# The bias of a graph product added by the matrix engine as a one-row product, where the vector engine added it before

**Trace summary.** How to read it: one execution, slowest core, us unless ns; L and a number is a source line. 1 busy time by engine, 2 the same in 40 slices (tenths; PEclk the granted TensorE clock), 3 DMA queues, 4 the chain that set the end, 5 groups by cost and what they waited for, 6 DMA issues and landing times.

```text
span 1300.4 us, 17108 instructions
## 1 busy us (share of the span) xinstructions
PE 1009.1 (78%) x5052; PEld 666.3 (51%) x5052; DVE 906.7 (70%) x2732; ACT 400.3 (31%) x1543; POOL 907.1 (70%) x900
## 2 busy tenths in 40 slices
PE   6147887775587988888888898887977788778876
PEld 3033466542355655555655565555655456455554
DVE  7554686389765778877677778877776876777621
ACT  7462261111232322233233332233332233222121
POOL 5576777777777777777777777777777777777200
PEclk9569998987787989898889989989888899888876
DMA  8876566765666666666666666666666656666210
GB/s 180 212 228 191 158 183 192 199 185 156 177 179 172 171 179 177 174 187 182 187 178 180 182 180 178 174 184 187 183 180 179 179 169 185 174 180 173 78 40 14
DMA packets 128227, 222.54 MB, mean 171 GB/s; under 512 B 26058, under 2 KB 86371, under 8 KB 128132
## 3 DMA queue, kind: packets, MB, share of 16 engines
q0 software_dynamic: 54752, 152.23, 41.7%
q1 hardware_dynamic: 73236, 69.18, 18.9%
q10 hardware_dynamic: 144, 0.01, 0.0%
HBM read 188.52 MB, written 32.82 MB: 170 GB/s over the span
## 4 chain that ended last, share of the span: by engine, by line
PE 33%; DVE 31%; issue 10%; POOL 9%; DMA 8%; ACT 8%; SPq 1%; DVEq 0%; ACTq 0%
POOL gath L648 9%; PE bank L1499 9%; ACT region L789 4%; DVE found L1103 4%; PE bank L1478 3%; PE bank L1611 3%; DVE hot L1115 3%; PE bank L1451 3%; DVE hot L1117 2%; DMA gath<-table,cols 2%; DVE match L1102 2%; DMA xn_in<-table 2%; PE bank L1626 2%; DVE match L1101 2%; PE bank L1550 2%
## 5 line engine op out<-in xcount | busy, mean ns | idle before, releaser
L648 POOL DMA_INDIRECT gath<-table,cols x831 | 843.1, 1015 | 263.0 <-issue 246.2
L1499 PE MATMUL bank<-gath,hot 128*64 128x256 f32 x1898 | 285.5, 451 | 162.9 <-DVE hot L1117 162.7
L1499 PEld LDWEIGHTS bank<-gath,hot 128*64 128x64 f32 x1898 | 146.5, 158 | 277.7 <-DVE hot L1117 188.1
L789 ACT ACTIVATE region<-bank,head 125x32 f32<-125x32 f32 x400 | 110.7, 346 | 5.1 <-DVE head L1199 5.1
L1103 DVE TENSOR_REDUCE found<-match 128x14 f32<-128x686 f32 (+1 forms) x119 | 103.2, 867 | 4.1
L789 ACT ACTIVATION_READ_ACCUMULATOR region<-bank,head 125x1 f32 x400 | 99.4, 266 | 0.0
L1101 DVE TENSOR_TENSOR match<-gath,rkey 128x336 f32<-128x336 f32 (+1 forms) x119 | 59.9, 504 | 53.4 <-DMA gath<-table,cols 52.1
L1626 PE MATMUL bank<-region 128*128 128x250 f32 x400 | 97.2, 387 | 0.0
L842 ACT ACTIVATE region<-bank,sb_s 128x250 f32<-128x250 f32 x24 | 11.3, 470 | 270.7 <-PE bank L1666 249.8
L1117 DVE TENSOR_TENSOR hot<-hot,wall 128x512 f32<-128x512 f32 (+1 forms) x120 | 82.9, 690 | 4.1
L1115 DVE TENSOR_TENSOR hot<-iota_w,rel 128x512 f32<-128x512 f32 (+1 forms) x120 | 82.7, 689 | 4.1
(11 more groups left out here) (255 smaller groups left out, 1734.7 us busy)
## 6 DMA issues: line engine op xcount, KB each, us to landing
gath<-table,cols POOLq DMA_INDIRECT x831
agg_dram<-s_out SPq DMA_DIRECT2D x119, 64.0 KB
xn_in<-table SPq DMA_DIRECT2D x25, 250.0 KB
region<-in_x_dram SPq DMA_DIRECT2D x25, 250.0 KB
region<-agg_dram SPq DMA_DIRECT2D x25, 250.0 KB
base_dram<-region SPq DMA_DIRECT2D x25, 250.0 KB
region<-base_dram SPq DMA_DIRECT2D x25, 250.0 KB
out_dram<-region SPq DMA_DIRECT2D x25, 250.0 KB
```

The source lines that it names most:

```text
L648: pool.indirect_dma_start(gath[:, BT * par + i], None, table[0:N, :], bass.IndirectOffsetOnAxis(ap=cols[:, b, i:i + 1], axis=0)).then_inc( ...
L789: last = act.activation(q_e[0:U, s, h * DH:(h + 1) * DH], bank[6][0:U, s * D + h * DH:s * D + (h + 1) * DH], ACT.Exp, bias=head[0:U, 0, i: ...
L1499: last = M(bank[par][WINDOW * h:WINDOW * h + WINDOW, 0:D], hot[:, k % 4, i], gath[:, slot, 0:D], start=(s == (1 if b == h == 0 else 0)), s ...
```

**Timings so far.**

- time, median of 3 runs (lowest to highest): 1301.65 us (1298.13 to 1307.67)
- the profiled execution, its span: 1302.12 us, 1300.4 us
- TensorE, VectorE, GpSimd, ScalarE busy: 1009.1, 906.7, 907.1, 400.3 us
- mean granted clock of TensorE: 0.871 of full speed
- gathers: L648, GpSimd: x831, mean 1015 ns; idle before them 263.0 us, 246.2 of it "issue"
- busy in the 200 us from 700 on: TensorE 169.12, VectorE 151.58, GpSimd 153.34 us
- busy in the 30 us from 1240 on: TensorE 23.99, VectorE 8.38, ScalarE 4.00, GpSimd 0.00 us

**Task.**

```python
xn = _layernorm(x, axis=-1)
x = x + _L0_gnn_ref(xn, ...) + _L0_mix_ref(xn[None], ...)[0]
x = x + _L0_ffn_ref(_layernorm(x, axis=-1)[None], ...)[0]

# _L0_gnn_ref: w = alpha[rel, 0], support = x @ weight
out = segment_sum(w[:, None] * support[col], row)
out = out + segment_sum(w[:, None] * support[row], col)
return out + bias                      # bias: 256 values, the same for every node
```

**Change tried.**

`base` leaves out its second pass, the addition of the broadcast bias, and the wait between the two. `graph_out` follows the two products of each half of a pair by a third that accumulates into the same bank: a row of ones (1 x 125) times the bias (1 x 256). The bias reaches the result through the same addition in `moments` as before. The same tile `gnnb_b` is read, now in its first partition only.

```diff
@@ base (VectorE)
                 for s in range(2):
-                    t.mark(V.scalar_tensor_tensor(base_o[0:U, s], o_n[0:U, s], rbase[0:U, s:s + 1], x_in[0:U, s],
-                                                  ALU.mult, ALU.add))
-                t.settle()
-                V.tensor_tensor(base_o[0:U], base_o[0:U], gnnb_b[0:U].unsqueeze(1).to_broadcast([U, 2, D]),
-                                ALU.add).then_inc(q_base, 1)
+                    ins = V.scalar_tensor_tensor(base_o[0:U, s], o_n[0:U, s], rbase[0:U, s:s + 1], x_in[0:U, s],
+                                                 ALU.mult, ALU.add)
+                ins.then_inc(q_base, 1)
@@ graph_out (TensorE)
                 for s in range(2):
+                    to = bank[banks(job)[1]][0:U, s * D:s * D + D]
                     for k in range(K2):
-                        last_ = M(bank[banks(job)[1]][0:U, s * D:s * D + D], agg_t[:, k, s * U:s * U + U], gnnw_s[:, k],
-                                  start=(k == 0), stop=(k == K2 - 1))
+                        M(to, agg_t[:, k, s * U:s * U + U], gnnw_s[:, k], start=(k == 0), stop=False)
+                    last_ = M(to, ones[0:1, 0:U], gnnb_b[0:1, :], start=False, stop=True)
                 last_.then_inc(f_y, 1)
```

**Outcome.** Slower: a run takes 1.7% more time than it did.

| | before | changed |
|---|---|---|
| median (lowest to highest) | 1304.66 us (1298.13 to 1308.48), 4 runs | 1323.72 us (1320.86 to 1330.93), 4 runs |
| profiled execution, its span | 1302.12 us, 1300.4 us | 1320.86 us, 1319.1 us |
| mean granted clock of TensorE | 0.871 | 0.876 |

The ratio is 1.0167, with a 95% interval of 1.0123 to 1.021: slower, and above the upper end of the forecast range (1314 us).

The account below looks back on a forecast made before the run. It took the loop of gathers to set the pace up to about 1205 us, then TensorE with short vector work to the end. 1301.65 + 3.7 (last two jobs) + 1 (waiting gathers) - 0.5 (VectorE) gave about 1305.8 us, range 1299 to 1314.

Parts of the forecast that it names:

- The price of a one-row product between products of 128 rows: On TensorE in `graph_out`: a one-row product costs about 0.92 us, 1.84 us per job, 46 us in all.
- In the stream nearly all of it should disappear: In the stream of gathers: nearly all of the 46 us of added TensorE work goes into its idle time.
- the 4.55 us of idle time ahead of the sums: TensorE's idle time in the stream, from near 817.6 us to the sums at 822.14 us, put down to VectorE.
- 1 us of cost in the whole stream: Where a gather now and then waits for a sum, a later TensorE may cost another 1 us in all.
- VectorE gets 0.7 us per job back: VectorE loses a 0.69 us pass per job but runs by the gathers' arrival, so only 0 to 1 us counted.
- The strongest way to the other side: Earlier one-hot matrices let sums and gathers run 0.7 us earlier in 15 of 25 jobs: -10.5 us, ending at 1294.8 us.
- The tail: At the kernel's end: the last two jobs' one-row products stand on the chain that ended last, 2 x 1.84 = 3.7 us.
- The sum: For the whole kernel: 1301.65 + 3.7 + 1 - 0.5, about 1305.8 us.

**Why the prediction was wrong.**

The main cause first. The kernel became slower by 1.0167 (18.7 us between the two profiled spans), and 17.0 us of that were lost in the stream of gathers, between job 2 (428 us) and job 14 (870 us), where the job period went from mostly 35.6 us to 37.6 us. The added products did go into idle time of TensorE. But by filling it they moved the half-clock stretch of TensorE: the group of sums right behind them (the second of four in a period) went from 3.0 to 3.7 us in most periods to 1.95 us, which gained nothing, as TensorE stood idle behind it anyway. It then idled 2.57 us instead of 0.92 us ahead of the next group, the third, and that one went from 1.95 us to 3.68 us. Behind it stands the query product, for which VectorE now waits 2.90 us in a period: 34.5 us in all from 440 to 864 us, where it was 4.0 us. With more TensorE work put into that second idle time, in the stream's jobs alone, the group had 1.95 us again and the stretch fell from 451.7 to 441.1 us; with about as much put into the idle time ahead of the group before it instead, it stayed at 450.5 us. As times of the whole kernel these two were 1316.95 us (1308.02 to 1323.87) and 1328.78 us (1325.45 to 1330.81).

Point by point:

- *The price of a one-row product between products of 128 rows, forecast as 0.92 us.* It was 0.77 us: in the changed kernel `graph_out` starts at 526.46 us and the mix product at 529.72 us, 3.26 us where it was 1.72 us before, so 1.54 us per job and not 1.84. If 0.43 us of it are its own time, as for a product of 128 rows, 0.34 us are lost around it. The rows show the engine's weight loads (PEld) idle whenever the number of rows changes:

```profile
1268.05 1.13 PE L1588 MATMUL bank<-gnnw_s,region 128*125 128x256 f32 x4
...
1269.10 0.29 PEld L1589 LDWEIGHTS bank<-gnnb_b,ones 1*125 1x125 f32 x2 [0.34 <-issue]
...
1269.73 0.72 PEld L1588 LDWEIGHTS bank<-gnnw_s,region 128*125 128x125 f32 x4 [0.34 <-issue]
```

  The Trainium skill, "TensorEngine Tiling (Array Packing)", section "Tiling Modes", says that changing the tiling mode drains TensorE. These 0.34 us would fit that if a one-row product runs in another mode than one of 128 rows, but no row here shows the mode, and no run tells a drain from another cause.
- *"In the stream nearly all of it should disappear", by the 4.55 us of idle time ahead of the sums.* The forecast gave the added work 1 us of cost in the whole stream. This is the step that failed: the stream became 17.0 us longer. The work disappeared and its effect did not. The idle time was read as a store to be spent, with the durations behind it taken as fixed. They were not: the row of the forecast itself shows 3.07 us for a group that takes 1.95 us elsewhere, at a granted clock of 0.61 over these 3 us: the clock had been lowered behind the idle time. Doing the 128-row graph products twice in the unchanged kernel, 1.7 us of quite ordinary work in the same idle time, gave the same period (37.5 to 37.7 us) and 1.0134 times the time.
- *The Trainium skill on this.* "TensorE: Matmul & The Clock Gate", section "Part 1: The HAM clock gate", says that the array's clock is halved after idleness and released by activity. The trace agrees in kind: 1.95 us and 3.68 us for the same group of sums, at a granted clock of 1.00 and 0.50. The forecast would have needed it applied to the next idle time and not only to the one being filled.
- *VectorE gets 0.7 us per job back, worth little because VectorE runs by the gathers' arrival.* Right in size (5.35 us instead of 6.07 us between two groups of one-hot matrices), and rightly counted as worth little. In the changed kernel the reason is another one: VectorE does not wait for a gather there, and the gain goes into the wait for the query product, which is 34.5 us in twelve waits against 25.9 us with the vector pass in place and the graph products doubled, 0.7 us more in each. With the pass alone taken away the ratio was 1.002 (0.9985 to 1.0055), so it gave nothing that can be measured and cost nothing either.
- *The strongest way to the other side, -10.5 us by one-hot matrices that VectorE makes earlier.* Did not happen, as that same run shows.
- *The tail, the one-row products of the last two jobs, forecast as +3.7 us.* From job 22 to the end it was 117.0 us before and 121.8 us after, +4.8 us. Three kernels without the one-row products had 117.0, 116.9 and 113.3 us, three with them 121.8, 120.0 and 118.7 us, so 4.4 us more on average, each of one execution. The term was about right in size; its place on the chain was not tried.
- *The sum.* +3.7 and +1 -0.5 gave 1305.8 us; the tail accounts for 4.8 of the 18.7 us, and for the stream, where it had +0.5 us in all, 17.0 us were measured.

That the price of TensorE's work, added up on a full engine, would give 1.5 to 1.8 us per job and so nearly the measured 1.97 us, is a coincidence: with 1.7 us more again the period did not change, and with 2.2 us more in the other place it became shorter.

Two things this does not cover. From job 14 on, added work costs about its own time, as a sum of TensorE's work would have it: with 2.2 and 1.7 us of extra products in these jobs too, job 14 to 22 took 334.8 and 335.5 us instead of 318.4 us. The one-row products cost nothing measurable there (318.4 us against 318.9 us), and why they got off free was not tried. And GpSimd, which issues gathers one behind the other, is close to being the limit itself: the time of the gathers of one period, estimated from their number between 440 and 864 us, is 36.6 us before and 37.3 us in the changed kernel. With the graph products doubled it is 36.5 us at a period of 37.5 us, so the half-clock group is enough for the loss; what the slower gathers of the changed kernel add to it is open.

**What to carry to other kernels.**

Before counting added TensorE work as free because it fits into idle time, look at the duration of the same group of instructions at every place of the period: where it has two values (here 1.95 and 3.68 us), the granted clock of the two says whether the engine's clock is the reason, and then a change that shortens one wait may lengthen the next and move the slow group there. Then ask which of the places stands on the chain, and whether it is about to become the slow one. Where a slow group on the chain stands behind an idle time that a stage of the same engine could fill, work put there may be worth more than work taken away.

**What the runs showed of the hardware that was not expected.**

- More work made a stretch shorter: with 2.2 us more TensorE work per job, job 2 to 14 took 438.8 and 441.1 us instead of 451.7 us, at a granted clock of 0.98 and 0.97 instead of 0.91 (440 to 864 us).
- The mean clock did not show the loss: from 440 to 864 us it was 0.92 before and 0.91 in the changed kernel, and the sums had 285.5 us of busy time in both. Where the half-clock stretch stood made the difference.
- The length of the idle time just ahead of a group does not settle its clock by itself: with 2.2 us of extra TensorE work ahead of the third group of sums in each period of the stream, second groups behind 2.49 and 3.25 us of idle time took 1.95 us (granted clock 1.00), while in the changed kernel the third behind 2.57 us took 3.68 us (0.50). What else settles it was not tried.
- A one-row product between 128-row products cost 0.77 us where a 128-row product cost 0.43 us.
